# A 30-step recurrence on eight graphs per core: the eight products of a step in another order, with one semaphore each and other PSUM banks

## The chip, the cores and the metric

The program runs on the eight cores of one Trainium2 chip; each core works on 8 of the 64 graphs and the cores exchange nothing. A time is device microseconds (us) of the slowest core. Engines are named as in the profile: PE is TensorE (PEld its weight loads), ACT ScalarE, DVE VectorE, POOL GpSimd, SP the queue that issues the DMAs.

## What is computed

Each graph is a 128x128 float32 array (128 nodes, 128 channels). First comes one relational layer, which gives `x1`; then a recurrence of 30 steps runs on the normalised `x1`, and its result is added to `x1`:

```python
x = x + gnn(layernorm(x), adj, weight, bias)
def step(h):
    h = h + 0.01 * tanh(h)
    h = h * sigmoid(h)
    h = layernorm(h) * ln_w + ln_b
    return h @ W.T + b
h = layernorm(x)
for _ in range(30): h = step(h)
x = x + h
```

## The kernel before

The eight graphs of a core, 0 to 7, form four duos: duo j holds graphs 2j and 2j+1, side by side in one 128x256 tile. Two duos are a wave: graphs 0 to 3 are wave 0, graphs 4 to 7 wave 1. All instructions are written by hand per engine, so the order on an engine is the order of the code, and semaphores hold the engines together.

The layer norm is folded. The weights `w_eff` are scaled and centred ahead of the loop, so that the mean falls out of the product, and the reciprocal root of the variance is applied to the product's result as a scale per row. That root is computed on DVE while PE is at the products, for a wave at a time, in three instructions (`root_step`, k = 0, 1, 2; the last is a scan, the row on tile `root`).

One step, with H the state:

1. ACT computes `T = tanh(H)` for duos 0 to 3 in that order (`tanh`).
2. U = H + T is made on PE for duos 0 and 3, as two matmuls with the identity that add up in PSUM (`h_plus_tanh`), and on DVE for duos 1 and 2 (`add_tanh`).
3. ACT computes `G = silu(U)` for duos 0 to 3 (`silu`). DVE takes the statistics of G (`g_stats`) and from them the roots of wave 0, then wave 1.
4. PE transposes G, graph by graph (`turn`); ACT copies each transposed duo from PSUM to `g_t` (`copy_gt`, which raises `gt_ready[j]`).
5. PE multiplies each graph's `g_t` by `w_eff` (`linear`). One semaphore per duo, `mm_ready[j]`, is raised by the second of a duo's two products.
6. The result is scaled by the root and the bias is added. For graphs 0, 1, 2, 4, 6, 7 DVE does both in one instruction (`result`) in the order 1, 0, 2, 4, 7, 6, with the scan of wave 1 between 1 and 0. For graphs 3 and 5 (`BY_ACT`) ACT scales into V (`scaled_result`) and POOL adds the bias (`add_bias`, raises `biased[g]`). The tanh of duo 1 in the next step waits for `biased[3]`, that of duo 2 for `biased[5]`.

On PE a step is thus: duo 0's H and T, duo 3's H and T, eight transposes, eight products. On ACT: four tanh, four silu, four copies, two scaled results. A float32 matmul of the program stands in the trace as two MATMULs with a weight load each; a transpose as one.

PSUM has eight banks. Bank j (0 to 3) holds duo j's U and later its transposed G in its first half; banks 4 to 7 hold the products of duos 0 to 3, both graphs of a duo side by side, but graph 3's product lies in the second half of bank 1 and graph 5's in that of bank 2.

Of the kernel before, what the change touches and what calls it, by code (L numbers as in the profile page):

```python
# [33 lines left out]
P = 128  # L34
# [3 lines left out]
GRAPHS = 64 // CORES  # L38
DUO = 2
DUOS = GRAPHS // DUO  # L40
# [45 lines left out]
def root_ops(n):  # L86

    return ROOT_OPS * (n + 1)
# [5 lines left out]


BY_ACT = (3, 5)

SUM_BY_DVE = (1, 2)
SUM_BY_PE = (0, 3)
# [5 lines left out]
def build(nc, x, adj_t, gw, gb, ln_w, ln_b, fw, fb, out):  # L105
    ctx = ExitStack()
    with ctx:
        def sb(name, shape, dt=FP32):
            return ctx.enter_context(nc.sbuf_tensor(name, shape, dt))

        def sem(name):
            return ctx.enter_context(nc.semaphore(name))

        def sems(name, n):
            return [sem(f"{name}{i}") for i in range(n)]
# [15 lines left out]
        w_eff = sb("w_eff", [P, P])  # L131
# [23 lines left out]
        g_t = sb("g_t", [P, DUOS, DUO, P])  # L155
# [13 lines left out]
        def root_of(g):  # L169
            at = (g % WAVE) * BLOCK + ROOT_AT  # L170
            return root[:, g // WAVE, at:at + 1]


        ps = ctx.enter_context(nc.psum_tensor("ps", [P, 8, BANK], FP32))
# [3 lines left out]
        def duo_bank(b):  # L178
            return ps[:, b, 0:DUO * P].rearrange("p (g c) -> p g c", g=DUO)
# [2 lines left out]
        gt_ps = [duo_bank(j) for j in range(DUOS)]  # L182
        mm_ps = [duo_bank(DUOS + j) for j in range(DUOS)]
        u_ps = gt_ps
        act_ps = [ps[:, j, DUO * P:(DUO + 1) * P] for j in range(DUOS)]

        def result_ps(g):

            j, e = divmod(g, DUO)
            return act_ps[j] if g in BY_ACT else mm_ps[j][:, e]  # L190

        wt_ps = ps[:, 2, 0:P]
        bt_ps = ps[:, 3, 0:P]
# [39 lines left out]
        silu_ready = sems("silu_ready", DUOS)  # L233
        turned = sems("turned", DUOS)
        gt_ready = sems("gt_ready", DUOS)
        mm_ready = sems("mm_ready", DUOS)
        o_ready = sems("o_ready", DUOS)
        stored = sem("stored")

# [4 lines left out]
        def _(sp):  # L244
# [16 lines left out]
            for w in range(WAVES):  # L261
                for j in range(w * PER_WAVE, (w + 1) * PER_WAVE):
                    sp.wait_ge(o_ready[j], 1)
                for g in BY_ACT:
                    if g // WAVE == w:
# [7 lines left out]
        def _(pool):  # L273
# [37 lines left out]
            def add_bias(i, g):  # L311
                j, e = divmod(g, DUO)
                final = i == STEPS - 1
                pool.wait_ge(scaled[g], i + 1)
                nc.gpsimd.tensor_tensor((o_sb if final else H)[:, j, e], V[:, j, e],  # L315
                                        x1b[:, j, e] if final else b_row[:], ALU.add).then_inc(biased[g], 1)

            pool.wait_ge(b_row_ready, 1)
            for i in range(STEPS):
                for g in BY_ACT:  # L320
                    add_bias(i, g)


        @block.scalar
        def _(act):

            act.wait_ge(ident_ready, 1)
            nc.scalar.activation(warm[:], ident[:, 0:1], ACT.Silu)


            act.wait_ge(adj_loaded[0], 16)
            nc.scalar.copy(adj_b[:, 0:PER_WAVE], adj_in[:, 0:PER_WAVE]).then_inc(adj_cast[0], 1)

            def normed(j):

                w = j // PER_WAVE
                act.wait_ge(shift_ready[w], 1)
                for e in range(DUO):
                    k = (j * DUO + e) % WAVE
                    last = nc.scalar.activation(xn[:, j, e], x_in[:, j, e], ACT.Identity, bias=mean_r[:, w, k:k + 1],  # L340
                                                scale=root_of(j * DUO + e))
                last.then_inc(xn_ready[j], 1)

            def copy_h(g):
                act.wait_ge(h_summed, g + 1)
                nc.scalar.copy(h_sb[:, g].rearrange("p r n -> p (r n)"), h_ps[g % H_BANKS]).then_inc(h_copied, 1)  # L346

            normed(0)
            normed(1)
            act.wait_ge(gw_loaded, 16)  # L350
            nc.scalar.mul(gw_s[:], gw_sb[:], 1.0 / XSCALE).then_inc(gw_scaled, 1)  # L351
            for g in range(H_BANKS):
                copy_h(g)
            normed(2)
            normed(3)
            for g in range(H_BANKS, GRAPHS):
                copy_h(g)
            act.wait_ge(w_turned, 1)
            nc.scalar.copy(w_eff[:], wt_ps).then_inc(w_eff_ready, 1)

            def tanh(i, j):
                act.wait_ge(h_ready[j], i + 1)
                for g in BY_ACT:
                    if g // DUO == j and i > 0:
                        act.wait_ge(biased[g], i)
                nc.scalar.activation(T[:, j], H[:, j], ACT.Tanh, scale=1.0 / HSCALE).then_inc(tanh_ready[j], 1)  # L366

            def silu(i, j):
                act.wait_ge(sum_ready[j], i + 1)
                source = u_ps[j] if j in SUM_BY_PE else U[:, j]  # L370
                nc.scalar.activation(G[:, j], source, ACT.Silu, scale=1.0 / HSCALE).then_inc(silu_ready[j], 1)  # L371

            def copy_gt(i, j):
                act.wait_ge(turned[j], i + 1)
                nc.scalar.copy(g_t[:, j], gt_ps[j]).then_inc(gt_ready[j], 1)  # L375

            def scaled_result(i, g):

                j, e = divmod(g, DUO)
                w = j // PER_WAVE  # L380
                act.wait_ge(mm_ready[j], i + 1)
                act.wait_ge(root_op[w], root_ops(FIRST_STEP + i))
                nc.scalar.activation(V[:, j, e], result_ps(g), ACT.Copy, scale=root_of(g)).then_inc(scaled[g], 1)  # L383

            for i in range(STEPS):
                for stage in (tanh, silu, copy_gt):
                    for j in range(DUOS):
                        stage(i, j)
                for g in BY_ACT:
                    scaled_result(i, g)  # L390
# [3 lines left out]
        def _(dve):  # L394
# [42 lines left out]
            def wait_root(n, w):  # L437
                dve.wait_ge(root_op[w], root_ops(n))
# [100 lines left out]
            def add_tanh(i, j):  # L539
                dve.wait_ge(tanh_ready[j], i + 1)  # L540
                tt(U[:, j], H[:, j], T[:, j], ALU.add).then_inc(sum_ready[j], 1)  # L541

            def g_stats(i, j):
                dve.wait_ge(silu_ready[j], i + 1)
                statistics(j, G)

            def result(i, g):

                j, e = divmod(g, DUO)
                final = i == STEPS - 1  # L550
                dve.wait_ge(mm_ready[j], i + 1)
                wait_root(FIRST_STEP + i, j // PER_WAVE)
                if i == 0:
                    dve.wait_ge(b_row_ready, 1)
                if final:
                    dve.wait_ge(x1b_ready[j], 1)
                done = stt(out=(o_sb if final else H)[:, j, e], in0=result_ps(g), scalar=root_of(g),  # L557
                           in1=x1b[:, j, e] if final else b_row[:], op0=ALU.mult, op1=ALU.add)
                if g in LAST_OF_DUO:
                    done.then_inc((o_ready if final else h_ready)[j], 1)  # L560

            LAST_OF_DUO = (0, 2, 4, 6)

            for i in range(STEPS):
                n = FIRST_STEP + i
                for j in SUM_BY_DVE:
                    add_tanh(i, j)
                g_stats(i, 0)
                g_stats(i, 1)
                g_stats(i, 2)  # L570
                root_step(n, 0, 0)
                g_stats(i, 3)

                for k in range(ROOT_OPS - 1):
                    root_step(n, 0, k + 1)
                    root_step(n, 1, k)
                result(i, 1)
                root_step(n, 1, ROOT_OPS - 1)
                for g in (0, 2, 4, 7, 6):
                    result(i, g)  # L580


# [1 line left out]
        def _(pe):  # L584
# [70 lines left out]
            def turn(i, j):  # L655
                pe.wait_ge(silu_ready[j], i + 1)
                for e in range(DUO):
                    last = nc.tensor.transpose(gt_ps[j][:, e], G[:, j, e], ident[:])  # L658
                last.then_inc(turned[j], 1)

            def linear(i, j):
                pe.wait_ge(gt_ready[j], i + 1)
                for e in range(DUO):
                    last = nc.tensor.matmul(result_ps(j * DUO + e), g_t[:, j, e], w_eff[:], start=True, stop=True)  # L664
                last.then_inc(mm_ready[j], 1)

            for i in range(STEPS):
                for j in SUM_BY_PE:
                    h_plus_tanh(i, j)
                for stage in (turn, linear):  # L670
                    for j in range(DUOS):
                        stage(i, j)


_SHARED = ["L0_gnn_weight", "L0_gnn_bias", "L0_ffn_ln_w", "L0_ffn_ln_b", "L0_ffn_W", "L0_ffn_b"]
# [29 lines left out]
```

## Time and profile before

| what | value |
|---|---|
| three runs, median | 178.36 us (177.51 to 178.94) |
| the profiled execution | 177.36 us |
| its slowest core (core 3), first to last instruction | 175.3 us |
| spans of all cores | 172.4 to 175.3 us |
| mean granted TensorE clock, cores | 0.984 to 0.998 of full speed |
| busy share: PE, DVE, ACT, POOL | 95%, 89%, 80%, 20% |
| products in the trace (two records each) | 480 MATMULs, 61.2 us |
| scaled results on ACT | 60, 22.0 us; 14.9 us idle before them |

The execution is 2.06 us longer than the span of its slowest core. Busy time of PE counts overlapping records of pipelined matmuls as one, so a busy PE may still be waiting between two of them; the starts of its instructions tell more than the share. A row of the timeline gives the start in us from the span's beginning and the length.

### The profile page before, as it was taken

How to read it: one execution, taken by the hardware profiler on the slowest of the kernel's cores; microseconds unless marked ns; L12 is line 12 of the kernel's file. 1: busy time of each engine (PE TensorE's matmuls, PEld its weight loads, DVE VectorE, ACT ScalarE, POOL GpSimd, SP SyncE). 2: the span in 40 equal slices, each digit the busy share in tenths (PEclk: the TensorE clock that was granted, in tenths of full speed). 3: DMA queues.
4: the chain of work that ended last, by engine and by line, in shares of the span. 5: the costliest groups of instructions: out<-in, count | busy, mean ns of one | idle time of the engine just before them, and what ended most of it. 6: DMA issues, size and time to landing. Idle time of an engine off the chain costs nothing.

```text
span 175.3 us, 3734 instructions; the slowest of 8 cores (172.4 to 175.3 us)
## 1 busy us (share of the span) xinstructions
PE 165.7 (95%) x1084; PEld 135.7 (77%) x1084; DVE 156.0 (89%) x601; ACT 140.3 (80%) x441; POOL 35.9 (20%) x101
## 2 busy tenths in 40 slices
PE   7759999999999999999999999999999999999980
PEld 7448988888777887888777788888887777888870
DVE  1964989999999999999999999999999999999990
ACT  3562628888998888888899888888889998888870
POOL 4017341210222222220122222222111222222210
PEclk9996999999999999999999999999999999999997
DMA  4960000000000000000000000000000000000003
GB/s 121 178 73 2 6 0 2 0 6 0 0 2 0 4 0 2 0 6 0 0 0 4 2 2 0 4 0 0 2 0 4 2 0 0 6 0 0 0 0 123
DMA packets 1892, 2.40 MB, mean 14 GB/s; under 512 B 208, under 2 KB 1104, under 8 KB 1872
## 3 DMA queue, kind: packets, MB, share of 16 engines
q1 hardware_dynamic: 1872, 2.16, 6.1%
q8 instruction: 9, 0.15, 0.4%
q14 instruction: 11, 0.09, 0.2%
HBM read 1.64 MB, written 0.52 MB: 12 GB/s over the span
## 4 chain that ended last, share of the span: by engine, by line
PE 84%; DMA 4%; DVE 3%; ACT 3%; issue 1%; SPq 1%; DVEq 0%
PE ps L664 30%; PE ps L653 19%; PE ps L658 15%; PE ps L649 13%; PE ps L605 5%; DMA gw_sb<-in_L_gnn_weight 4%; ACT T L366 2%; PE ps L593 1%; SPq L248 1%; DVE st L401 1%; DVE H L506 1%; ACT V L383 1%; DVE root L430 0%; DVE o_sb L557 0%; ACT gw_s L351 0%
## 5 line engine op out<-in xcount | busy, mean ns | idle before, releaser
L664 PE MATMUL ps<-w_eff,g_t 128*128 128x128 f32 x480 | 61.2, 281 | 0.0
L664 PEld LDWEIGHTS ps<-w_eff,g_t 128*128 128x128 f32 x480 | 55.8, 191 | 1.9
L557 DVE SCALAR_TENSOR_TENSOR H<-ps,root,b_row 128x128 f32<-128x128 f32 x174 | 50.7, 342 | 0.8
L315 POOL TENSOR_TENSOR H<-V,b_row 128x128 f32<-128x128 f32 x58 | 26.0, 455 | 116.3 <-ACT V L383 116.3
L401 DVE BATCH_NORM_STATS2 st<-G 128x6 f32<-128x256 f32 x120 | 45.3, 424 | 4.4 <-ACT G L371 2.1
L366 ACT ACTIVATE T<-H 128x256 f32<-128x256 f32 x120 | 43.2, 407 | 4.5 <-DVE H L506 3.5
L653 PE MATMUL ps<-T,ident 128*128 128x256 f32 x120 | 41.8, 429 | 0.3 <-ACT T L366 0.2
L649 PE MATMUL ps<-H,ident 128*128 128x256 f32 x120 | 35.9, 381 | 0.1
L375 ACT COPY g_t<-ps 128x256 f32<-128x256 f32 x120 | 35.9, 396 | 0.0
L383 ACT ACTIVATE V<-ps,root 128x128 f32<-128x128 f32 x60 | 22.0, 367 | 14.9 <-PE ps L664 12.6
L658 PE MATMUL ps<-ident,G 128*128 128x128 f32 x240 | 32.3, 277 | 0.0
L653 PEld LDWEIGHTS ps<-T,ident 128*128 128x128 f32 x120 | 17.8, 188 | 17.9 <-ACT T L366 17.9
L658 PEld LDWEIGHTS ps<-ident,G 128*128 128x128 f32 x240 | 27.6, 140 | 4.7
L541 DVE TENSOR_TENSOR U<-H,T 128x256 f32<-128x256 f32 x60 | 25.3, 425 | 0.7 <-ACT T L366 0.5
L371 ACT ACTIVATE G<-ps 128x256 f32<-128x256 f32 x60 | 22.4, 374 | 0.0
L649 PEld LDWEIGHTS ps<-H,ident 128*128 128x128 f32 x120 | 19.3, 190 | 3.1 <-DVE H L506 0.5
L371 ACT ACTIVATE G<-U 128x256 f32<-128x256 f32 x60 | 21.3, 404 | 0.0
L430 DVE TENSOR_TENSOR_SCAN root<-factors,coefs 128x64 f32<-128x64 f32 x64 | 18.3, 286 | 0.1
L419 DVE TENSOR_SCALAR factors<-st 128x16 f32<-128x16 f32 x64 | 11.2, 175 | 0.2
L605 PEld LDWEIGHTS ps<-gw_s,h_sb 128*128 128x128 f32 x64 | 8.9, 218 | 3.1 <-ACT h_sb L346 2.6
L605 PE MATMUL ps<-gw_s,h_sb 128*128 128x128 f32 x64 | 9.2, 304 | 2.1 <-ACT h_sb L346 2.1
L426 DVE TENSOR_SCALAR factors<-factors 128x40 int32<-128x40 int32 x64 | 10.6, 166 | 0.1
(47 smaller groups left out, 59.4 us busy)
## 6 DMA issues: line engine op xcount, KB each, us to landing
adj_in<-in_adj SPq DMA_DIRECT2D x2, 256.0 KB, 5.2
out<-o_sb SPq DMA_DIRECT2D x2, 256.0 KB, 3.1
x_in<-in_x SPq DMA_DIRECT2D x2, 128.0 KB, 2.8
x_in<-in_x SPq DMA_DIRECT2D x1, 256.0 KB, 4.3
gw_sb<-in_L_gnn_weight SPq DMA_DIRECT2D x1, 256.0 KB, 7.1
fw_sb<-in_L_ffn_W SPq DMA_DIRECT2D x1, 64.0 KB, 6.1
gb_row<-in_L_gnn_bias SPq DMA_DIRECT2D x1, 64.0 KB, 6.4
lnw_row<-in_L_ffn_ln_w SPq DMA_DIRECT2D x1, 64.0 KB, 7.6
```

The costliest lines, as they stand in the source:

```text
L315: nc.gpsimd.tensor_tensor((o_sb if final else H)[:, j, e], V[:, j, e], x1b[:, j, e] if final else b_row[:], ALU.add).then_inc(biased[g], 1)
L366: nc.scalar.activation(T[:, j], H[:, j], ACT.Tanh, scale=1.0 / HSCALE).then_inc(tanh_ready[j], 1)
L371: nc.scalar.activation(G[:, j], source, ACT.Silu, scale=1.0 / HSCALE).then_inc(silu_ready[j], 1)
L375: nc.scalar.copy(g_t[:, j], gt_ps[j]).then_inc(gt_ready[j], 1)
L401: nc.vector.bn_stats(st[:, j], src[:, j].rearrange("p g c -> p c g")).then_inc(stats_ready[j // PER_WAVE], 1)
L541: tt(U[:, j], H[:, j], T[:, j], ALU.add).then_inc(sum_ready[j], 1)
L557: done = stt(out=(o_sb if final else H)[:, j, e], in0=result_ps(g), scalar=root_of(g), in1=x1b[:, j, e] if final else b_row[:], op0=ALU.mu ...
L605: last = nc.tensor.matmul(y_ps[j][:, e], h_sb[:, g, r], gw_s[:, r], start=(r == 0), stop=(r == R - 1))
L649: nc.tensor.matmul(u_ps[j], ident[:], H[:, j], start=True, stop=False)
L653: nc.tensor.matmul(u_ps[j], ident[:], T[:, j], start=False, stop=True).then_inc(sum_ready[j], 1)
L658: last = nc.tensor.transpose(gt_ps[j][:, e], G[:, j, e], ident[:])
L664: last = nc.tensor.matmul(result_ps(j * DUO + e), g_t[:, j, e], w_eff[:], start=True, stop=True)
```

## The change

The products are made in the order 0, 3, 5, 1, 2, 4, 7, 6 (`PRODUCTS`) instead of 0 to 7; each raises a semaphore of its own (`product_ready[g]`), and each waits for its duo's `gt_ready`. The readers on ACT and DVE wait for their own graph's semaphore. The second graph of every duo now has its product in the second half of bank j, the first graph's stays in bank 4 + j, so the two products of a duo never share a bank. On DVE the results of graphs 0 and 1 change places, and the semaphore that tells that duo 0's H is there is raised by result 1.

```diff
+PRODUCTS = (0, 3, 5, 1, 2, 4, 7, 6)
...
-        act_ps = [ps[:, j, DUO * P:(DUO + 1) * P] for j in range(DUOS)]
+        beside_ps = [ps[:, j, DUO * P:(DUO + 1) * P] for j in range(DUOS)]
...
-            return act_ps[j] if g in BY_ACT else mm_ps[j][:, e]
+            return beside_ps[j] if e == 1 else mm_ps[j][:, 0]
...
-        mm_ready = sems("mm_ready", DUOS)
+        product_ready = sems("product_ready", GRAPHS)
...
-                act.wait_ge(mm_ready[j], i + 1)
+                act.wait_ge(product_ready[g], i + 1)
...
-                dve.wait_ge(mm_ready[j], i + 1)
+                dve.wait_ge(product_ready[g], i + 1)
...
-            LAST_OF_DUO = (0, 2, 4, 6)
+            LAST_OF_DUO = (1, 2, 4, 6)
...
-                result(i, 1)
+                result(i, 0)
                 root_step(n, 1, ROOT_OPS - 1)
-                for g in (0, 2, 4, 7, 6):
+                for g in (1, 2, 4, 7, 6):
                     result(i, g)
...
-            def linear(i, j):
+            def product(i, g):
+                j, e = divmod(g, DUO)
                 pe.wait_ge(gt_ready[j], i + 1)
-                for e in range(DUO):
-                    last = nc.tensor.matmul(result_ps(j * DUO + e), g_t[:, j, e], w_eff[:], start=True, stop=True)
-                last.then_inc(mm_ready[j], 1)
+                nc.tensor.matmul(result_ps(g), g_t[:, j, e], w_eff[:], start=True, stop=True).then_inc(product_ready[g], 1)
...
-                for stage in (turn, linear):
-                    for j in range(DUOS):
-                        stage(i, j)
+                for j in range(DUOS):
+                    turn(i, j)
+                for g in PRODUCTS:
+                    product(i, g)
```

On PE, the first six products of a step in the program before; in brackets the semaphores for which an instruction waits:

```order
L664 MATMUL ps<-w_eff,g_t 128x128 [waits gt_ready0]
L664 MATMUL ps<-w_eff,g_t 128x128
L664 MATMUL ps<-w_eff,g_t 128x128 [waits gt_ready1]
L664 MATMUL ps<-w_eff,g_t 128x128
L664 MATMUL ps<-w_eff,g_t 128x128 [waits gt_ready2]
L664 MATMUL ps<-w_eff,g_t 128x128
```

And the first six in the changed program, graphs 0, 3, 5, 1, 2, 4 (lines are one higher there):

```order
L665 MATMUL ps<-w_eff,g_t 128x128 [waits gt_ready0]
L665 MATMUL ps<-w_eff,g_t 128x128 [waits gt_ready1]
L665 MATMUL ps<-w_eff,g_t 128x128 [waits gt_ready2]
L665 MATMUL ps<-w_eff,g_t 128x128 [waits gt_ready0]
L665 MATMUL ps<-w_eff,g_t 128x128 [waits gt_ready1]
L665 MATMUL ps<-w_eff,g_t 128x128 [waits gt_ready2]
```

The wait for duo 1's copy has moved from the third product to the second, that for duo 2's from the fifth to the third.

On ACT, the two scaled results at the end of a step and the four tanh of the next, before:

```order
L383 ACTIVATE V<-ps,root 128x128 [waits root_op0,mm_ready1]
L383 ACTIVATE V<-ps,root 128x128 [waits root_op1,mm_ready2]
L366 ACTIVATE T<-H 128x256 [waits h_ready0]
L366 ACTIVATE T<-H 128x256 [waits biased3,h_ready1]
L366 ACTIVATE T<-H 128x256 [waits biased5,h_ready2]
L366 ACTIVATE T<-H 128x256 [waits h_ready3]
```

And in the changed program:

```order
L384 ACTIVATE V<-ps,root 128x128 [waits root_op0,product_ready3]
L384 ACTIVATE V<-ps,root 128x128 [waits root_op1,product_ready5]
L367 ACTIVATE T<-H 128x256 [waits h_ready0]
L367 ACTIVATE T<-H 128x256 [waits biased3,h_ready1]
L367 ACTIVATE T<-H 128x256 [waits biased5,h_ready2]
L367 ACTIVATE T<-H 128x256 [waits h_ready3]
```

Nothing has moved on ACT itself; what it waits for is raised by the second and third product instead of the fourth and sixth.

On DVE, from the second root instruction of wave 1 to the last result, before:

```order
L426 TENSOR_SCALAR factors<-factors 128x4x5x2 [waits root_op1]
L557 SCALAR_TENSOR_TENSOR H<-ps,root,b_row 128x128 [waits root_op0,mm_ready0]
L430 SCALAR_TENSOR_TENSOR root<-factors,coefs 128x64 [waits root_op1]
L557 SCALAR_TENSOR_TENSOR H<-ps,root,b_row 128x128 [waits root_op0,mm_ready0]
L557 SCALAR_TENSOR_TENSOR H<-ps,root,b_row 128x128 [waits root_op0,mm_ready1]
L557 SCALAR_TENSOR_TENSOR H<-ps,root,b_row 128x128 [waits root_op1,mm_ready2]
L557 SCALAR_TENSOR_TENSOR H<-ps,root,b_row 128x128 [waits root_op1,mm_ready3] x2
```

And in the changed program:

```order
L427 TENSOR_SCALAR factors<-factors 128x4x5x2 [waits root_op1]
L558 SCALAR_TENSOR_TENSOR H<-ps,root,b_row 128x128 [waits root_op0,product_ready0]
L431 SCALAR_TENSOR_TENSOR root<-factors,coefs 128x64 [waits root_op1]
L558 SCALAR_TENSOR_TENSOR H<-ps,root,b_row 128x128 [waits root_op0,product_ready1]
L558 SCALAR_TENSOR_TENSOR H<-ps,root,b_row 128x128 [waits root_op0,product_ready2]
L558 SCALAR_TENSOR_TENSOR H<-ps,root,b_row 128x128 [waits root_op1,product_ready4]
L558 SCALAR_TENSOR_TENSOR H<-ps,root,b_row 128x128 [waits root_op1,product_ready7]
L558 SCALAR_TENSOR_TENSOR H<-ps,root,b_row 128x128 [waits root_op1,product_ready6]
```

The number and kind of DVE's instructions are as they were; result 0 now stands ahead of the scan and result 1 behind it.

## Rows read from the trace of the kernel before

**Rows 1.** The page: busy time by engine, and the chain's share by engine

```profile
PE 165.7 (95%) x1084; PEld 135.7 (77%) x1084; DVE 156.0 (89%) x601; ACT 140.3 (80%) x441; POOL 35.9 (20%) x101
PE 84%; DMA 4%; DVE 3%; ACT 3%; issue 1%; SPq 1%; DVEq 0%
...
L383 ACT ACTIVATE V<-ps,root 128x128 f32<-128x128 f32 x60 | 22.0, 367 | 14.9 <-PE ps L664 12.6
```

**Rows 2.** The chain that ended last, in time: start, length, engine and line

```profile
100.76 1.88 PE ps L664 x16
102.64 0.43 PE ps L649 x2
...
105.60 1.88 PE ps L664 x16
```

**Rows 3.** Timeline of ACT: scaled results 3 and 5, tanh 0 and 2, silu 0

```profile
101.78 0.37 ACT L383 ACTIVATE V<-ps,root 128x128 f32<-128x128 f32 x1 [0.42 <-PE ps L664]
102.23 0.37 ACT L383 ACTIVATE V<-ps,root 128x128 f32<-128x128 f32 x1
102.49 0.41 ACT L366 ACTIVATE T<-H 128x256 f32<-128x256 f32 x1
...
103.22 0.42 ACT L366 ACTIVATE T<-H 128x256 f32<-128x256 f32 x1
...
103.85 0.36 ACT L371 ACTIVATE G<-ps 128x256 f32<-128x256 f32 x1
```

**Rows 4.** Timeline of POOL: the bias of graphs 3 and 5

```profile
102.22 0.46 POOL L315 TENSOR_TENSOR H<-V,b_row 128x128 f32<-128x128 f32 x1 [3.94 <-ACT V L383]
102.67 0.45 POOL L315 TENSOR_TENSOR H<-V,b_row 128x128 f32<-128x128 f32 x1
```

**Rows 5.** Timeline of DVE: scan of wave 1, results 0, 2, 4, statistics of duo 0

```profile
101.69 0.28 DVE L430 TENSOR_TENSOR_SCAN root<-factors,coefs 128x64 f32<-128x64 f32 x1
101.88 0.32 DVE L557 SCALAR_TENSOR_TENSOR H<-ps,root,b_row 128x128 f32<-128x128 f32 x1
102.12 0.34 DVE L557 SCALAR_TENSOR_TENSOR H<-ps,root,b_row 128x128 f32<-128x128 f32 x1
102.38 0.34 DVE L557 SCALAR_TENSOR_TENSOR H<-ps,root,b_row 128x128 f32<-128x128 f32 x1
...
104.24 0.43 DVE L401 BATCH_NORM_STATS2 st<-G 128x6 f32<-128x256 f32 x1 [0.15 <-ACT G L371]
```

**Rows 6.** Timeline of ACT: copies of duos 1, 2; silu 3, copy 0

```profile
100.42 0.39 ACT L375 COPY g_t<-ps 128x256 f32<-128x256 f32 x1
100.68 0.41 ACT L375 COPY g_t<-ps 128x256 f32<-128x256 f32 x1
...
104.73 0.38 ACT L371 ACTIVATE G<-ps 128x256 f32<-128x256 f32 x1
105.01 0.37 ACT L375 COPY g_t<-ps 128x256 f32<-128x256 f32 x1
```

**Rows 7.** Timeline of PE: first matmul of product 0, later products

```profile
100.59 0.36 PE L664 MATMUL ps<-w_eff,g_t 128*128 128x128 f32 x1
...
100.80 0.39 PE L664 MATMUL ps<-w_eff,g_t 128*128 128x128 f32 x2
...
101.91 0.39 PE L664 MATMUL ps<-w_eff,g_t 128*128 128x128 f32 x2
```

**Rows 8.** Timeline of PEld: weight loads of the second and third product

```profile
100.80 0.19 PEld L664 LDWEIGHTS ps<-w_eff,g_t 128*128 128x128 f32 x1
...
101.02 0.19 PEld L664 LDWEIGHTS ps<-w_eff,g_t 128*128 128x128 f32 x1
```

**Rows 9.** Timeline: T's first weight load, duo 0; T's first matmul, duo 3

```profile
102.95 0.19 PEld L653 LDWEIGHTS ps<-T,ident 128*128 128x128 f32 x1 [0.28 <-ACT T L366]
...
103.70 0.38 PE L649 MATMUL ps<-H,ident 128*128 128x256 f32 x1
103.99 0.48 PE L653 MATMUL ps<-T,ident 128*128 128x256 f32 x1
```

## The prediction, made before the changed kernel ran

> **What bounds the kernel now.** I began with busy time and chain on the page: PE is busy 95% of the span and the chain gives PE 84% [rows 1]. That alone would say that only fewer PE columns help, and the change removes none. So I went on to the chain in order of time, for one steady step: from one step's products to the next's it takes 105.60 - 100.76 = 4.84 us [rows 2]. The eight products are 1.88 of it, and a 256-wide pair on H is 0.43 [rows 2]. PE's starts show that the chain flatters PE. The first load for duo 0's T stands behind 0.28 of idle loads and waits for ACT's tanh; duo 3's first T matmul starts 0.29 after the second H matmul where half a pair is 0.22, and takes 0.48 where an H matmul takes 0.38 [rows 9]. PE waits for ACT twice a step.
>
> ACT in turn: in the step shown it idles 0.42 ahead of result 3, for the products, and 14.9 us in all 30 steps [rows 3, 1]. Then comes what I take for the real loop. Result 5 starts at 102.23, although result 3 was done at 101.78 + 0.37 = 102.15: it waited for duo 2's semaphore, which the sixth product raises. POOL's bias of graph 5 runs from 102.67 to 103.12 [rows 4]. The tanh of duo 2 waits for that and starts at 103.22; unheld it would follow tanh 0 by two places. Two places further on, from 103.22 to silu 0 at 103.85, are 0.63, so unheld is 102.49 + 0.63 = 103.12 [rows 3]. Both the late start of tanh 0 and the extra 0.10 come from results 3 and 5. DVE's statistics start behind silu 0, after 0.15 of idleness [rows 5]. From there on all is a chain back to the products. So the bound is a loop: third duo's products, result 5, bias 5, tanh 2, silu, copies, products. PE, busy as it looks, is on it only for the six products ahead of the semaphore.
>
> **What the change removes.** Product 5 moves from sixth to third place, product 3 from fourth to second. A product takes two matmul starts of 0.11 each (two weight loads of two successive products stand at 100.80 and 101.02, [rows 8]), so the releases come some 0.66 and 0.44 earlier as far as PE goes. Not all can be used: result 5 also needs the root of wave 1. DVE's scan of it ends at 101.69 + 0.28 = 101.97 [rows 5]. The handover I take from bias 5 to tanh 2, which like result 5 has two waits of which the second in the code comes last: 103.22 - 103.12 = 0.10 [rows 3, 4]. Result 5 can thus start at 102.07 instead of 102.23. That is the gain, 0.16 to 0.17 a step; the rest of the 0.66 is lost to the root. The edit of DVE's order costs nothing there: result 0 simply stands where result 1 stood, ahead of the scan.
>
> Does it come through? Bias 5 would start 0.08 after the end of result 5, as bias 3 did (102.15 to 102.22, [rows 3, 4]): 102.07 + 0.37 + 0.08 = 102.52, and end at 102.97. Bias 3 is released earlier still and is out of the way. Tanh 0 follows result 5 by 0.26 as now, at 102.33, and duo 0's H, last written by DVE from 101.88 to 102.20 [rows 5], is there. Tanh 2 unheld would be 102.33 + 0.63 = 102.96, with bias 5 it is 102.97 + 0.10 = 103.07: 0.15 to 0.17 earlier than 103.22. Silu 0 follows, and with it DVE's statistics, which start at 104.24 in the step shown and stand behind 0.15 of idle time that goes [rows 5]. From the statistics to the scan there is no idleness, so the scan moves by the same amount and the gain repeats in each step. The new loop, scan to result 5 to bias 5 to tanh 2 to silu 0 to statistics to scan, is 4.84 - 0.17 = 4.67.
>
> **What the change adds.** Two new stalls on PE. Product 3 in second place needs copy 1, which ends at 100.42 + 0.39 = 100.81; a load starts 0.05 after the tanh that releases it ends (102.49 + 0.41 = 102.90 to 102.95, [rows 3, 9]), so at 100.86 where the second product's load stands now at 100.80 [rows 6, 8]: 0.06. Product 5 needs copy 2, which ends at 101.09, so its load is at 101.14 where it would be at 101.02 + 0.06 = 101.08: 0.06 again, 0.11 to 0.12 together. From below a stall cannot be under zero, since the place is kept in order; from above I take each as dear as the dearest wait of PE in the step, duo 3's T: its loss is 103.99 + 0.10 (its first matmul takes 0.48 against 0.38) less the 103.70 + 0.22 at which it was due, 0.17 [rows 9]; two make 0.34. I take 0.11, as the copies' ends give it directly.
>
> Who is hit? The later products are all 0.11 late. Fourth place is now product 1: the release of result 3 at 101.78 was fourth place too, so product 1 is there at 101.87 and result 1 on DVE stands at 101.88 [rows 3, 5]: just covered, no margin. Fifth place is 0.22 on, at 102.09, for result 2 at 102.12; sixth 102.31 for result 4 at 102.38 [rows 5]. Should this cover be gone, each 0.01 is DVE's. And PE's own loop gets tight. From copy 0 at 105.01 to its product 0, a step after 100.59 and so at 105.43, is 0.42 [rows 6, 7]; products 1.88 with the restart of the first; stalls 0.11; H and T of duo 0 and H of duo 3 without waits 3 x 0.43 = 1.29; from T of duo 3 to silu 3, 104.73 - 103.99 less the 0.10 restart, 0.64; silu 3 to copy 0, 0.28 [rows 2, 6, 9]. Sum 4.62, 0.05 under the new loop. So PE's waits for tanh, 0.15 and 0.17 a step, shrink to almost nothing, and PE is next to late.
>
> The four added increments and four added waits a step on PE: a pair that begins with an increment (sixth product, from 101.91) spans 0.39, a pair without one (from 100.80) 0.39 [rows 7]. I take nothing for them. The Trainium skill, TensorE: Matmul & The Clock Gate, "The cost: per-tile semaphore tail", has each increment cost about 26 ns because they are done one after the other, stated for tiles that run side by side; by that, four more would be an estimated 0.11 a step, PE's loop 4.73, the gain 0.11 a step and the result about 175.2. The trace does not agree: 0.39 with and without.
>
> **Sum.** 29 transitions from step to step at 0.17 make 4.9; the last step's end moves by hundredths and the work ahead of the steps not at all. The profiled execution, 177.36 at a span of 175.3, would be 172.4; it lies 0.6% under the median of the three runs, and on that median, 178.36, I forecast 173.4.
>
> **Rivals.**
> 1. PE's two new waits cost the upper bound, 0.34 a step: PE's loop is then 4.62 - 0.11 + 0.34 = 4.85, and PE waits for copies what it used to wait for tanh. That is 0.01 a step slower, 0.3 in all: 178.7; with a further 0.05 a step of late DVE results (cover of result 1 gone) 180.1. It decides from 0.33 of stall a step. Against it are the ends of the copies, which give 0.11. Chance 0.05.
> 2. No change: the edit moves products but the loop stays, because tanh 2 is held by something that the rows do not tell apart from bias 5, or the scan comes late each step, as everything upstream of it on DVE hangs on silu. Time 178.4. For it: result 5 gets only a quarter of what its product gains. Against it: the rows give scan and bias their own ends. Chance 0.07.
> 3. A smaller gain: result 1 is not covered, and DVE, whose results follow one another without gaps, passes 0.05 to 0.10 to duo 3's H and PE. The loop is 4.72 to 4.77, the gain 2 to 3.5, the time 174.9 to 176.4. For it is the margin of 0.01. Chance 0.12.
> 4. A larger gain: the handover from scan to result 5 is 0.03, as from silu 0, which ends at 103.85 + 0.36 = 104.21, to the statistics at 104.24 [rows 3, 5], and the copies come in time. PE's loop without stalls is 4.51, the loop through the scan then 4.60: 29 x 0.24 = 7.0, time 171.4. Chance 0.06.
> 5. Increments hold up PE after all. If each of the four added ones cost the restart seen at product 0 (0.36 against 0.28, [rows 7]), 0.32 a step, PE's loop would be 4.94 and the kernel 29 x 0.10 slower, 181.3. Chance 0.02, as the pairs are alike.
>
> **How the numbers follow.** The forecast's own case, a loop of 4.63 to 4.70, has the rest, 0.68, and 172.3 to 174.5. The range goes from 171.7, short of case 4, to 175.9, into case 3: with these at about half their chance it holds some 0.78. Faster by over 1%, which is about what a measurement of this kernel can tell from no change, is under 176.6: the forecast, 3 and 4, together 0.86; within 1% is case 2 and the edge of 1 and 3, 0.09; slower 0.05.
>
> **What would show it.** After: a step of 4.67; ACT's idle time ahead of V some 0.2 a step instead of 0.42, with the wait for DVE's root and not for PE; result 5 about 0.1 after the end of the scan; bias 3 and bias 5 no longer back to back on POOL; PE's loads for products 3 and 5 waiting for copies, 0.06 each, and the waits for tanh shrunk. Wrong it would be if those two waits are far longer, if result 1 waits for its product, or if tanh 2 starts no earlier against silu 3 of the step before.

## The result, and the profile after

The changed kernel takes 172.02 us (median of 4 runs, 171.95 to 172.13) where the kernel before, run beside it, takes 178.15 (177.51 to 178.94): a ratio of 0.965, with a 95% interval of 0.961 to 0.970. The profiled execution takes 171.96 us instead of 177.36, its slowest core 169.8 instead of 175.3. Some executions below, among them three of the six of the version with the scan first, were over 1.5% longer than the fastest of the same kernel or had a die at a lower granted clock (0.82 to 0.84 in one of 188.72 us), and the medians and ratios from here on are those of the others.

On the page, PE is as busy as before, and yet the chain no longer runs through it. The rows answer to [rows 1]: busy time, the chain's share by engine, ACT's scaled results with the idle time before them, and the weight loads for T.

```profile
PE 161.1 (95%) x1084; PEld 140.0 (82%) x1084; DVE 153.0 (90%) x601; ACT 140.4 (83%) x441; POOL 37.0 (22%) x101
DVE 44%; ACT 29%; issue 11%; PE 8%; DMA 4%; SPq 0%; ACTq 0%; DVEq 0%
L384 ACT ACTIVATE V<-ps,root 128x128 f32<-128x128 f32 x60 | 22.1, 368 | 10.1 <-DVE root L431 8.5
L654 PEld LDWEIGHTS ps<-T,ident 128*128 128x128 f32 x120 | 20.2, 189 | 7.6 <-ACT T L367 6.1
```

Before, the wait ahead of V ended on PE; now it ends on DVE's root, 0.28 us a step. The group of the loads in the kernel before was:

```profile
L653 PEld LDWEIGHTS ps<-T,ident 128*128 128x128 f32 x120 | 17.8, 188 | 17.9 <-ACT T L366 17.9
```

The idle time of the loads for T fell from 17.9 to 7.6 us. What PE itself lost is less than that, since a load can idle while the matmuls ahead of it still run; it is read from the matmuls' starts below. The chain in order of time, for one steady step of the changed kernel (start, length, engine and line):

```profile
91.72 0.38 ACT T L367
...
93.17 1.09 DVE st L402 x3
...
95.45 0.29 DVE root L431
...
95.83 0.29 ACT V L384
...
96.40 0.38 ACT T L367
```

From tanh 1 to tanh 1 it is 96.40 - 91.72 = 4.68 us, where a step was 4.84 [rows 2], and the pieces are those of the forecast's new loop: statistics, scan of wave 1, result 5, tanh. The chain stays on ACT there and does not name POOL; the timeline shows the held tanh 2. Here are ACT, POOL and DVE of that step, as in [rows 3 to 5]:

```profile
95.18 0.37 ACT L384 ACTIVATE V<-ps,root 128x128 f32<-128x128 f32 x1
95.83 0.37 ACT L384 ACTIVATE V<-ps,root 128x128 f32<-128x128 f32 x1 [0.29 <-DVE root L431]
96.82 0.42 ACT L367 ACTIVATE T<-H 128x256 f32<-128x256 f32 x1
95.62 0.46 POOL L316 TENSOR_TENSOR H<-V,b_row 128x128 f32<-128x128 f32 x1 [3.57 <-ACT V L384]
96.27 0.46 POOL L316 TENSOR_TENSOR H<-V,b_row 128x128 f32<-128x128 f32 x1 [0.20 <-ACT V L384]
95.45 0.28 DVE L431 TENSOR_TENSOR_SCAN root<-factors,coefs 128x64 f32<-128x64 f32 x1
95.65 0.35 DVE L558 SCALAR_TENSOR_TENSOR H<-ps,root,b_row 128x128 f32<-128x128 f32 x1
96.69 0.35 DVE L558 SCALAR_TENSOR_TENSOR H<-ps,root,b_row 128x128 f32<-128x128 f32 x1
96.95 0.42 DVE L542 TENSOR_TENSOR U<-H,T 128x256 f32<-128x256 f32 x1
97.28 0.42 DVE L542 TENSOR_TENSOR U<-H,T 128x256 f32<-128x256 f32 x1
```

The scan ends at 95.73 and result 5 starts at 95.83, 0.10 later; bias 5 ends at 96.73 and tanh 2 starts at 96.82. Bias 3 is done 0.20 before bias 5 begins; before, the two ran back to back [rows 4]. Result 1 starts 0.20 after the scan's start; result 0, which had that place before, started 0.19 after it [rows 5], so result 1 waits at most 0.01 for its product.

On PE, the first weight loads of products 0, 3 and 5:

```profile
94.35 0.19 PEld L665 LDWEIGHTS ps<-w_eff,g_t 128*128 128x128 f32 x1
94.62 0.19 PEld L665 LDWEIGHTS ps<-w_eff,g_t 128*128 128x128 f32 x1
94.90 0.19 PEld L665 LDWEIGHTS ps<-w_eff,g_t 128*128 128x128 f32 x1
```

They are 0.27 and 0.28 apart where two products were 0.22 apart [rows 8]: the two new stalls, 0.05 to 0.06 each. The busy time of all products' matmuls grew from 61.2 to 64.4 us, 3.2 or 0.11 a step. In return PE hardly waits for tanh any more. Duo 0's T matmuls follow those on H without a gap (starts 96.34, 96.56, 96.78), and duo 3's first one starts on time, 0.21 after the second H matmul at 97.43, and takes 0.44 where an H matmul takes 0.38:

```profile
97.64 0.44 PE L654 MATMUL ps<-T,ident 128*128 128x256 f32 x1
```

In this step PE loses 0.06 to its waits for tanh, where the prediction read 0.15 and 0.17 in the kernel before.

Where the 5.5 us of span went, by the start of tanh 0 in steps 0 and 29 (ACT's timeline, first of before, then of the changed kernel):

```profile
20.76 0.42 ACT L366 ACTIVATE T<-H 128x256 f32<-128x256 f32 x1
165.47 0.41 ACT L366 ACTIVATE T<-H 128x256 f32<-128x256 f32 x1
171.17 0.34 SPq L267 DMA_DIRECT2D out<-o_sb  x1
```

```profile
21.77 0.42 ACT L367 ACTIVATE T<-H 128x256 f32<-128x256 f32 x1
161.68 0.41 ACT L367 ACTIVATE T<-H 128x256 f32<-128x256 f32 x1
167.37 0.34 SPq L268 DMA_DIRECT2D out<-o_sb  x1
```

The 29 transitions took 144.71 and now take 139.91: 4.8 us less. The slowest core of the changed kernel started its steps 1.0 later. From tanh 0 of step 29 to the issue of the last output transfer it is 5.70 and 5.69, no change; but from there to the end of the span it is 4.1 before and 2.4 after, 1.7 less. So of the 5.5, 4.8 lie in the steps and 0.7 in work that the change does not touch.

### The profile page after: what moved, and what is told of

Same layout as the page of the kernel before. It is cut to its first block, busy times and chain, and to the rows that moved or that the text cites. A ratio compares the mean times of both kernels' runs of the same rounds, so it can differ in the third digit from the quotient of the medians.

```text
span 169.8 us, 3734 instructions; the slowest of 8 cores (167.7 to 169.8 us)
## 1 busy us (share of the span) xinstructions
PE 161.1 (95%) x1084; PEld 140.0 (82%) x1084; DVE 153.0 (90%) x601; ACT 140.4 (83%) x441; POOL 37.0 (22%) x101
## 4 chain that ended last, share of the span: by engine, by line
DVE 44%; ACT 29%; issue 11%; PE 8%; DMA 4%; SPq 0%; ACTq 0%; DVEq 0%
DVE st L402 26%; ACT T L367 19%; DVE root L431 9%; ACT V L384 5%; ACT G L372 5%; PE ps L606 5%; DVE factors L420 4%; DMA adj_in<-in_adj 4%; PE ps L594 3%; DVE factors L427 3%; DVE H L558 2%; DVE H L507 1%; DVE mask L469 1%; DVE o_sb L558 1%; SPq L249 0%
## 5 line engine op out<-in xcount | busy, mean ns | idle before, releaser
L665 PE MATMUL ps<-w_eff,g_t 128*128 128x128 f32 x480 | 64.4, 287 | 0.0
L665 PEld LDWEIGHTS ps<-w_eff,g_t 128*128 128x128 f32 x480 | 59.0, 190 | 1.8
L654 PE MATMUL ps<-T,ident 128*128 128x256 f32 x120 | 37.5, 394 | 0.1
L654 PEld LDWEIGHTS ps<-T,ident 128*128 128x128 f32 x120 | 20.2, 189 | 7.6 <-ACT T L367 6.1
L542 DVE TENSOR_TENSOR U<-H,T 128x256 f32<-128x256 f32 x60 | 22.6, 418 | 0.2 <-ACT T L367 0.2
L650 PEld LDWEIGHTS ps<-H,ident 128*128 128x128 f32 x120 | 18.4, 190 | 4.1 <-DVE H L507 0.5
L594 PE MATMUL ps<-mask,part 128*128 128x512 f16 x16 | 5.6, 504 | 4.4 <-DVE mask L469 4.4
```

Source lines behind the costliest of these rows:

```text
L650: nc.tensor.matmul(u_ps[j], ident[:], H[:, j], start=True, stop=False)
L654: nc.tensor.matmul(u_ps[j], ident[:], T[:, j], start=False, stop=True).then_inc(sum_ready[j], 1)
L665: nc.tensor.matmul(result_ps(g), g_t[:, j, e], w_eff[:], start=True, stop=True).then_inc(product_ready[g], 1)
```

## The experiments

The theory, A: a step is a loop from the release of result 5 over bias 5, tanh 2, silu and statistics or copies back to that release, and what counts is when both result 3 and result 5 can start. The rivals: C, the finer semaphores or the banks gain; B, result 3 alone; D, PE or the order of DVE's results is the bound now; E, part of the gain lies in the output's transfers. All edits are to the changed kernel, and all ratios are to the kernel before, run beside it.

**Old order, everything else new.**

```diff
-PRODUCTS = (0, 3, 5, 1, 2, 4, 7, 6)
+PRODUCTS = (0, 1, 2, 3, 4, 5, 6, 7)
```

> The changed kernel with the products in the old order 0 to 7; the eight semaphores, the banks and DVE's order stay. Theory A (the step is a loop through result 5, bias 5 and the next tanh 2, so only the earlier places of products 3 and 5 gain): products 3 and 5 are back in places four and six, a step is 4.84 to 4.85 us, the time 177 to 178.5. Rival C (releasing DVE graph by graph, or keeping a duo's products in two banks, is what gains): a step stays at 4.69, the time 172 to 173.

Measured: 176.91 us, ratio 0.999 (0.996 to 1.001), and the wait ahead of V is back on PE to the tenth:

```profile
L384 ACT ACTIVATE V<-ps,root 128x128 f32<-128x128 f32 x60 | 22.0, 367 | 14.9 <-PE ps L665 12.6
```

C falls: semaphores, banks and DVE's exchange of results 0 and 1 gain nothing by themselves that the interval would show. The semaphores are what lets a reader start on one graph of a duo. The new order with both products of a duo in one bank was not tried, so whether it needs the other banks is not shown.

**Product 3 early, product 5 not.** Product 5 stays in sixth place.

```diff
-PRODUCTS = (0, 3, 5, 1, 2, 4, 7, 6)
+PRODUCTS = (0, 1, 3, 2, 4, 5, 7, 6)
```

> The changed kernel with the order 0, 1, 3, 2, 4, 5, 7, 6: product 3 in third place and without a wait for its copy, product 5 in the old sixth place. Theory A: result 5 starts on product 5 as before, bias 5 cannot start earlier, a step is 4.84, the time 177 to 178.5. Rival B (what gains is that ACT's wait for result 3 is shorter): ACT is released 0.22 earlier than before for result 3 and the step is 4.70 to 4.75, the time 173 to 175.

Measured: 176.92 us, ratio 0.999 (0.996 to 1.002). In one step on ACT and POOL:

```profile
95.62 0.37 ACT L384 ACTIVATE V<-ps,root 128x128 f32<-128x128 f32 x1 [0.20 <-PE ps L665]
96.29 0.37 ACT L384 ACTIVATE V<-ps,root 128x128 f32<-128x128 f32 x1 [0.30 <-PE ps L665]
91.71 0.41 ACT L367 ACTIVATE T<-H 128x256 f32<-128x256 f32 x1
96.56 0.41 ACT L367 ACTIVATE T<-H 128x256 f32<-128x256 f32 x1
```

The wait of result 3 is halved, 0.20 instead of the 0.42 of [rows 3], but result 5 now waits 0.30, and from tanh 0 to tanh 0 it is 96.56 - 91.71 = 4.85. B falls: ACT's idle time was moved, not saved. The other half, product 5 early and product 3 in its old place, was not tried. One place, 0.22, would let result 5 start at 102.01 instead of 102.23; it could follow result 3 at 101.78 + 0.26 = 102.04 (0.26 as from result 5 to tanh 0, [rows 3]); and the scan allows no start before 102.07. So an estimate from these rows is that product 5 alone, one place earlier, would give the same step.

**No stalls on PE.**

```diff
-PRODUCTS = (0, 3, 5, 1, 2, 4, 7, 6)
+PRODUCTS = (0, 1, 3, 5, 2, 4, 7, 6)
```

> The changed kernel with the order 0, 1, 3, 5, 2, 4, 7, 6: products 3 and 5 in places three and four, where by the copies' ends neither waits, and product 1 in second place. Theory A (the scan of wave 1, not the product, starts result 5 now; PE's two stalls of 0.06 lie beside the bound): a step stays at 4.68 to 4.69, the time 172 within 0.5, and PE's loads for T of duo 0 and duo 3 wait longer by what the stalls took. Rival D (PE has become the bound, its two stalls are paid): a step is 4.57 to 4.60, the time 168.5 to 169.5.

Measured: 172.35 us, ratio 0.972 (0.966 to 0.978); from tanh 0 to tanh 0 a step is 94.94 - 90.25 = 4.69. The timeline of ACT and DVE:

```profile
89.47 0.37 ACT L384 ACTIVATE V<-ps,root 128x128 f32<-128x128 f32 x1 [0.20 <-PE ps L665]
89.61 0.28 DVE L431 TENSOR_TENSOR_SCAN root<-factors,coefs 128x64 f32<-128x64 f32 x1
89.98 0.37 ACT L384 ACTIVATE V<-ps,root 128x128 f32<-128x128 f32 x1
90.25 0.41 ACT L367 ACTIVATE T<-H 128x256 f32<-128x256 f32 x1
94.94 0.41 ACT L367 ACTIVATE T<-H 128x256 f32<-128x256 f32 x1
```

Result 3 starts 0.14 ahead of the scan, where it is 0.27 in the changed kernel, so 0.13 later; result 5 starts 0.37 behind the scan's start, against 0.38. What product 3 lost did not matter, and result 5 still goes by the scan. The step does not move. The busy time of the products' matmuls is back at 61.2 us, so the two stalls are gone, and the idle time of the loads for T grows from 7.6 to 10.9 us instead. D falls for the changed kernel, and PE's stalls are shown to be covered there.

**The scan late.**

```diff
                 result(i, 0)
-                root_step(n, 1, ROOT_OPS - 1)
-                for g in (1, 2, 4, 7, 6):
+                result(i, 1)
+                root_step(n, 1, ROOT_OPS - 1)
+                for g in (2, 4, 7, 6):
                     result(i, g)
```

> The changed kernel with DVE's scan of wave 1 behind result 1 instead of ahead of it; nothing else moves. Theory A (scan to result 5 to bias 5 to tanh 2 is the loop now): the scan starts some 0.47 us later (95.92 instead of 95.45 in the step read), result 5 with it, and a step is 5.0 to 5.1, the time 182 to 185. Rival D (PE is the bound): DVE's results have at most 0.1 to 0.2 of cover, a step is 4.69 to 4.80, the time 172 to 175.5.

Measured: 186.80 us, ratio 1.054 (1.049 to 1.059); from tanh 0 to tanh 0 102.39 - 97.21 = 5.18 us on ACT's timeline:

```profile
102.12 0.37 ACT L384 ACTIVATE V<-ps,root 128x128 f32<-128x128 f32 x1 [0.78 <-DVE root L431]
97.21 0.41 ACT L367 ACTIVATE T<-H 128x256 f32<-128x256 f32 x1
102.39 0.41 ACT L367 ACTIVATE T<-H 128x256 f32<-128x256 f32 x1
```

One place for one DVE instruction costs 0.49 us a step, all of it as a longer wait of result 5 for the scan, 0.78 instead of 0.29. It is more than result 1's own length, because result 1 waits for its product in fourth place: on DVE's timeline it starts at 101.45, 0.46 after result 0 at 100.99, where the scan of the changed kernel starts 0.26 after result 0. The step is above A's 5.0 to 5.1 and the time 1.8 us above its upper end. The direction and the place are A's, and D is excluded.

**The new order in the last step alone.**

```diff
-                for g in PRODUCTS:
+                for g in PRODUCTS if i == STEPS - 1 else range(GRAPHS):
                     product(i, g)
```

> The changed kernel with the old order of products 0 to 7 in steps 0 to 28 and the new order in step 29 alone. Of the 6.1 us gained, 4.65 lie between tanh 0 of step 1 and tanh 0 of step 29; some 1.4 lie behind the last result, where on three cores the output's transfer landed 3.7 to 4.0 us after its issue before and 2.0 to 2.6 after. Theory A (the landing differs from execution to execution and is no part of the change): steps of 4.84, landings of either kind, the time that of the kernel before within 0.4. Rival E (with the new order the two output transfers are issued further apart, 0.75 instead of 0.56 us, and so land sooner): 1 to 1.5 us faster than before, and no core of this run has a landing over 3 us.

Measured: 176.61 us beside 176.66, ratio 1.000 (0.996 to 1.003). In this run the output landed soon after its issue, as in the changed kernel (2.1 us on its page) and not as in the first profile of before (3.1). The rows are from the pages of this run and of the run without stalls, which has the new order in all steps; they end with the median time to landing:

```profile
out<-o_sb SPq DMA_DIRECT2D x2, 256.0 KB, 2.1
```

```profile
out<-o_sb SPq DMA_DIRECT2D x2, 256.0 KB, 3.6
```

E was half right on the profile, no core landing over 3 us, and wrong on the time: no gain. The other profiles agree that the order is not the reason. The old order has both kinds of landing, 3.1 to 3.3 on three cores of the kernel before and at most 2.4 on any core of the first experiment, and so has the new one, 2.0 to 2.5 on all cores of the changed kernel and 3.6 on one core of the run without stalls. The order of the products is not the source of the 1.7 us behind the last issue.

**The changed kernel again**, beside the kernel before on the chip of this run.

> The changed kernel as it is, to stand beside the others on one chip. Theory A: the steps give 29 x 0.16 = 4.65 us and the landing of the output comes out as it will, so 4.6 to 5.2 faster than before in the medians of more runs (ratio 0.971 to 0.974). Rival E: 6.0 or more again (ratio 0.966 or less).

Measured: 172.04 us beside 176.66, ratio 0.973 (0.969 to 0.977), 4.6 us less, which is A's number. The kernel before had 178.15 in the first comparison, 177.23 beside the first four experiments and 176.66 here; the changed kernel 172.02 and 172.04. What differs between 6.1 and 4.6 is thus the time of the kernel before in the two comparisons, not that of the changed kernel.

**The scan first.**

```diff
-                result(i, 0)
                 root_step(n, 1, ROOT_OPS - 1)
-                for g in (1, 2, 4, 7, 6):
+                for g in (0, 1, 2, 4, 7, 6):
                     result(i, g)
```

> The changed kernel with DVE's scan of wave 1 ahead of result 0 instead of behind it. Theory A (the scan starts result 5 and so the loop): result 5 is released by up to 0.25 earlier, but results 0 to 6 come 0.1 later and tanh 0 then waits for result 1, so the step gets a little shorter, 4.64 to 4.67, and the time 0.6 to 1.4 under the changed kernel's. Rival D (PE or the order of DVE's results is the bound, not the scan): a step of 4.69 or more, the time the same or 1 to 3 longer.

Measured: 170.09 us, ratio 0.962 (0.956 to 0.968). The chain in time ("issue" is time in which nothing that the profile shows was waited for):

```profile
89.07 0.10 ACT T L367
...
92.89 0.03 DVE root L431
...
93.09 0.60 DVE H L558 x2
93.69 0.02 issue
93.71 0.10 ACT T L367
```

A step is 93.71 - 89.07 = 4.64, and the chain now goes from the scan over results 0 and 1 to tanh 0, no more over result 5. The wait of result 5 for the scan is gone, and the step is 0.04 to 0.05 shorter, as A expected. The time is 2.0 us under the changed kernel's where A gave 0.6 to 1.4 and the steps make 1.2 to 1.5; it rests on three executions, so the step is the surer figure.

**Scan first, and no stalls on PE**: both edits, that of the scan and the order 0, 1, 3, 5, 2, 4, 7, 6.

> As e8 with the order of products 0, 1, 3, 5, 2, 4, 7, 6, in which neither 3 nor 5 waits for its copy. Theory A: with the scan out of the way PE's stalls of 0.06 are nearer to the bound, a step is 4.63 to 4.66, 0 to 0.6 under e8 in all. Rival D: 4.58 or less, 1.5 and more under e8.

Measured: 170.47 us, ratio 0.965 (0.960 to 0.971). From tanh 0 to tanh 0:

```profile
89.41 0.25 ACT T L367
...
94.02 0.25 ACT T L367
```

That is 4.61, between what A gave (4.63 to 4.66) and D (4.58 or less), and 0.03 under the scan alone. PE's sum of duo 0 and the silu 0 that reads it, with the scan first and then in this run:

```profile
89.81 0.59 PE L653 MATMUL ps<-T,ident 128*128 128x256 f32 x2
90.44 0.39 ACT L372 ACTIVATE G<-ps 128x256 f32<-128x256 f32 x1
```

```profile
90.06 0.59 PE L653 MATMUL ps<-T,ident 128*128 128x256 f32 x2
90.77 0.37 ACT L372 ACTIVATE G<-ps 128x256 f32<-128x256 f32 x1
```

With the scan first the sum ends at 90.40, 1.33 after tanh 0, and silu 0 starts 0.04 behind it: PE holds it. In this run the sum ends at 90.65, 1.24 after tanh 0, and silu 0 starts 0.12 behind it. So with the result path shortened PE's stalls begin to count, if not one for one. By steps this is the best version. By their times the last two cannot be told apart, as their intervals overlap, and both are faster than the kernel before by more than their intervals.

## Why the prediction was right, and where not

It gave 173.4 (171.7 to 175.9) and the median came out at 172.02, within the range and 1.4 below. Nearly all of the 1.4 lies outside the steps, so where in the range the time fell was luck and not the mechanism's doing.

- **The bound.** Shown: the loop through result 5, not PE's busy time. The order of the products decides (old order: ratio 0.999), and product 3 alone is not enough (0.999). That the scan takes over is shown from both sides, by the scan late and the scan first. That bias 5 on POOL holds tanh 2 by 0.10 is read from the timeline, where tanh 2 starts 0.09 to 0.10 after the bias in both kernels; no run takes that bias away.
- **The gain a step.** 0.17 forecast from the scan's end plus a handover of 0.10, and a loop of 4.67; 4.68 in the chain, with that very handover of 0.10. Over 29 transitions 4.9 was forecast and 4.8 found in the profiled executions.
- **PE.** The two stalls of 0.06 and the waits for tanh that shrink to almost nothing (0.06 a step left of 0.15 and 0.17) were both right, as the starts on PE show. That the loop covers the stalls was right too. PE was next, as forecast: once the scan is out of the way, taking the stalls out gains 0.03 a step.
- **ACT.** The wait ahead of result 5 was given as some 0.2 and is 0.28 a step. It costs nothing, since the scan's end and the handover alone set the start of result 5.
- **DVE.** Wrong in one step. "Idle time that goes", the 0.15 ahead of the statistics of duo 0, is still there: 4.4 us in all before the change, and after it, in the group on the page:

```profile
L402 DVE BATCH_NORM_STATS2 st<-G 128x6 f32<-128x256 f32 x120 | 45.2, 422 | 4.3 <-ACT G L372 0.3
```

DVE found its time elsewhere. Before, the last result and the two sums started like this:

```profile
102.94 0.34 DVE L557 SCALAR_TENSOR_TENSOR H<-ps,root,b_row 128x128 f32<-128x128 f32 x1
103.23 0.42 DVE L541 TENSOR_TENSOR U<-H,T 128x256 f32<-128x256 f32 x1
103.67 0.42 DVE L541 TENSOR_TENSOR U<-H,T 128x256 f32<-128x256 f32 x1
```

The starts are 0.29 and 0.44 apart; in the changed kernel's rows above (96.69, 96.95, 97.28) 0.26 and 0.33. These were waits for tanh 1 and tanh 2 of 0.03 and 0.11, hidden because one record overlaps the next by some 0.08 and so no idle time shows. As the sums came earlier by as much as silu 0 did, the idleness behind them stayed.

- **The term that was mis-sized** is the one outside the steps, taken as unchanged. In the compared executions it was some 1.3 us in the median. The landings in the other runs and the second comparison (4.6 us) show that it is not the change's. From the last issue to the end the first profile of before has 4.1 us on its slowest core, the changed kernel's 2.4; why the output lands late on some cores in some executions was not settled.
- **The rivals.** The first falls with the stalls of 0.06, the second with the step that moved. The third was nearer than the text allowed: product 1, 0.11 behind the 101.78 of result 3, is at 101.89 and not 101.87, which leaves result 1 at 101.88 no cover. It was covered all the same, as result 1's start shows. Increments on every product cost nothing that the old order's run could show, which has them all and stands at 0.999. That is against the estimate of 0.11 a step from the Trainium skill, TensorE: Matmul & The Clock Gate, "The cost: per-tile semaphore tail", whose case is tiles side by side: in the old order six products with three added increments lie on the loop, and three at 26 ns in 29 steps would be an estimated 2.3 us. The larger gain (171.4) needed a shorter scan-to-result handover, which stayed 0.10; a step of 4.64 was reached by moving the scan instead.

## What to carry to other kernels

An engine at 95% need not be the bound: follow what ends last around one turn of the loop, and read the starts of neighbouring instructions, since waits of a tenth hide under overlapping records. The other way round, idle time of PE's weight loads need not be lost: here 7.6 us of it, 0.25 a step, stood beside 0.06 a step that the matmuls lost. When a few consumers feed the slowest path, make their inputs first, and count the gain no further than the next thing that the same consumer waits for; here the scan cut the 0.66 by which product 5 came earlier to 0.16. Removing such a bound shows the next at once, so a reorder on the producer is worth trying together with one on the other input.

## What the runs showed of the hardware

An instruction on ACT with two waits started 0.09 to 0.10 us after the event of the second, the scan or POOL's bias. Where an instruction has one wait it was 0.02 to 0.03: DVE's statistics behind silu [rows 3, 5], and on ACT itself tanh 0 behind result 1 with the scan first. No run changes the number of waits alone, so that the second wait is the reason is not shown; in loops of 4.7 us with four handovers the difference is worth counting. Increments on all eight products instead of four left the time at 0.999 (0.996 to 1.001). The output's last transfer, the same 256 KB each time, ended its span 2.4 us after the issue in one execution and 4.1 in another.
